# A graph network's mean and relation passes: one-hots and row scaling moved from VectorE to ScalarE

## What was changed

In the two passes ScalarE makes the one-hot: for each tile the square of (place of the edge minus column), then for the whole group relu(1 - square). ScalarE also scales the rows, one activation per tile with the factor of each partition. VectorE keeps the squares of the attributes, their sums, the reciprocals and the relation factors. The attributes of the mean pass are loaded into the same tile, right behind the gathered row, so that one activation of 192 columns scales both; the squared norm of a node moves from behind its features to before them. The attribute loads write two pieces of 64 floats per partition where they wrote one of 128.

```diff
@@ edge_pass
-        rows = m.sb("rows", [P, SLOTS, G, row_width])
+        beside = ATTR if scaled is not None and attributes is not None else 0
+        rows = m.sb("rows", [P, SLOTS, G, row_width + beside])
+        gathers = rows[:, :, :, 0:row_width]
+        if scaled is not None:
+            away = m.sb("away", [P, G, P])
...
-            attrs = m.sb("attrs", [P, SLOTS, G, ATTR])
+            attrs = rows[:, :, :, row_width:] if scaled is not None else m.sb("attrs", [P, SLOTS, G, ATTR])
+            squares = m.sb("squares", [P, G, ATTR])
...
-                    sp.dma_start(attrs[:, s, 2 * q:2 * q + 2, :].rearrange("p j f -> p (j f)"),
-                                 attributes[bass.ds(first, PAIR), :].rearrange("(p j) f -> p (j f)", p=P)
+                    sp.dma_start(attrs[:, s, 2 * q:2 * q + 2, :],
+                                 attributes[bass.ds(first, PAIR), :].rearrange("(p j) f -> p j f", p=P)
...
-                        nc.gpsimd.indirect_dma_start(rows[:, s, t, :], None, table,
+                        nc.gpsimd.indirect_dma_start(gathers[:, s, t, :], None, table,
...
@@ block.scalar
+                def mark(g, s, reused=True):
+                    if reused:
+                        act.wait_ge(summed, g - (SLOTS - 1))
+                        act.sem_inc(atick, 1)
+                    if since(g, 1):
+                        act.wait_ge(hot_made, g)
+                        act.sem_inc(atick, 1)
+                    for t in range(G):
+                        nc.scalar.activation(away[:, t, :], k.count[:], ACT.Square, scale=-1.0,
+                                             bias=rec[:, bass.ds(g * G + t, 1), 1:2].rearrange("p a w -> p (a w)")
+                                             ).then_inc(apart, 1)
+                    act.wait_ge(apart, g * G + G)
+                    act.sem_inc(atick, 1)
+                    nc.scalar.activation(hot[:, s], away[:], ACT.Relu, scale=-1.0, bias=1.0).then_inc(hot_made, 1)
+
+                def scale(g, s, b):
+                    act.wait_ge(scale_made, g + 1)
+                    act.sem_inc(atick, 1)
+                    if since(g, 2):
+                        act.wait_ge(summed, g - 1)
+                        act.sem_inc(atick, 1)
+                    for t in range(G):
+                        last = nc.scalar.activation(msg[:, b, t, :], rows[:, s, t, scaled:scaled + width], ACT.Copy,
+                                                    scale=tmp[:, b, 2, t, 0:1])
+                    last.then_inc(weighed, 1)
+
                 def body(g, s, u):
+                    if scaled is not None and not since(g, 1):
+                        act.wait_ge(made, 1)
+                        mark(0, 0, False)
+                        mark(1, 1, False)
...
                         nc.scalar.activation(tmp[:, s % 2, 1, :, 0:words], tmp[:, s % 2, 0, :, 0:words],
                                              func).then_inc(raised, 1)
+                    if scaled is not None:
+                        if ahead(g, 2):
+                            mark(g + 2, (s + 2) % SLOTS, since(g, 2))
+                        scale(g, s, s % 2)
                     if pair is not None and ahead(g, 2):
                         copy_out(g + 2, s % 2)
@@ block.vector
+            by_act = scaled is not None
...
-                if not since(g, 1):
+                if not since(g, 1) and not by_act:
                     mark(0, 0)
                     mark(1, 1)
...
+                if by_act and since(g, 2):
+                    v.wait_ge(weighed, g - 1)
+                    v.sem_inc(vtick, 1)
...
-                if ahead(g, 2):
+                if ahead(g, 2) and not by_act:
                     mark(g + 2, (s + 2) % SLOTS)
...
-                weigh(1, *given).then_inc(weighed, 1)
+                weigh(1, *given).then_inc(scale_made if by_act else weighed, 1)
@@ weigh_normed
-            c.step(nc.vector.tensor_mul(msg[:, :, FEAT:FEAT + ATTR], attrs, attrs), add)
-            c.step(nc.vector.tensor_reduce(tmp[:, 0, :, 0], msg[:, :, FEAT:FEAT + ATTR], AX, ALU.add), add)
-            return nc.vector.tensor_add(squares, squares, rows[:, :, FEAT:FEAT + 1])
+            c.step(nc.vector.tensor_mul(squared, attrs, attrs), add)
+            c.step(nc.vector.tensor_reduce(tmp[:, 0, :, 0], squared, AX, ALU.add), add)
+            return nc.vector.tensor_add(squares, squares, rows[:, :, 0:1])
         c.step(nc.vector.tensor_scalar(inv, tmp[:, 1, :, 0:1], 1e-12, None, ALU.max))
-        c.step(nc.vector.reciprocal(inv, inv))
-        nc.vector.tensor_mul(msg[:, :, 0:FEAT], rows[:, :, 0:FEAT], inv.broadcast_to([P, G, FEAT]))
-        return nc.vector.tensor_mul(msg[:, :, FEAT:FEAT + ATTR], attrs, inv.broadcast_to([P, G, ATTR]))
-    return weigh, 4
+        return nc.vector.reciprocal(inv, inv)
+    return weigh, 3
@@ weigh_relation
         c.step(nc.vector.tensor_mul(tmp[:, 1], tmp[:, 0], own))
-        c.step(nc.vector.tensor_reduce(tmp[:, 2, :, 0], tmp[:, 1], AX, ALU.add))
-        return nc.vector.tensor_mul(msg, rows, tmp[:, 2, :, 0:1].broadcast_to([P, G, FEAT]))
-    return weigh, 3
+        return nc.vector.tensor_reduce(tmp[:, 2, :, 0], tmp[:, 1], AX, ALU.add)
+    return weigh, 2
@@ gnn_kernel
-                    c.did(nc.vector.tensor_copy(wide[:, :, 0:FEAT], k.x[:]))
+                    c.did(nc.vector.tensor_copy(wide[:, :, 1:FEAT + 1], k.x[:]))
...
-                    c.step(nc.vector.tensor_reduce(wide[:, :, FEAT], square[:], AX, ALU.add))
+                    c.step(nc.vector.tensor_reduce(wide[:, :, 0], square[:], AX, ALU.add))
...
-                      row_width=FEAT + 1, attributes=edge_attr_64, func=ACT.Sqrt)
+                      row_width=FEAT + 1, attributes=edge_attr_64, func=ACT.Sqrt, scaled=1)
...
-                      pair=k.per_rel)
+                      pair=k.per_rel, scaled=0)
```

More of the change, by code:

```diff
@@ L1021, in edge_pass @@
 def edge_pass(nc, k, name, order, width, weigh, steps, *, index=None, table=None, stream=None, row_width=FEAT,
-              attributes=None, pair=None, func=None, words=1, counts=False, scatter=None):
+              attributes=None, pair=None, func=None, words=1, counts=False, scatter=None, scaled=None):
     with ExitStack() as ctx:
@@ L1072, in edge_pass @@
         told = m.sem("told")
+        apart, scale_made, parted = m.sem("apart"), m.sem("scale_made"), m.sem("parted")
         vtick, ptick, atick, etick, stick = (m.sem(x) for x in ("vtick", "ptick", "atick", "etick", "stick"))
@@ L1143, in _ @@
                 scatter_by_src(nc, k, pool, m, *scatter)
-        if pair is not None or func is not None:
+        if pair is not None or func is not None or scaled is not None:
             @block.scalar
@@ L1171, in _ @@
             pe.wait_ge(landed, 16)
+            pe.wait_ge(parted, 1)
             def turn(g, b):
@@ L1242, in _ @@
                                                     parts[:, :, q, :]))
+            v.sem_inc(parted, 1)
             start = c.n
+            by_act = scaled is not None
             def add(g, s, q, win):
@@ L1286, in body @@
                     v.sem_inc(vtick, 1)
-                given = (v, c, add_next, msg[:, b], rows[:, s], attrs[:, s] if attributes is not None else None, own,
+                if by_act and since(g, 2):
+                    v.wait_ge(weighed, g - 1)
+                    v.sem_inc(vtick, 1)
+                given = (v, c, add_next, squares[:] if attributes is not None else None if by_act else msg[:, b], rows[:, s], attrs[:, s] if attributes is not None else None, own,
                          rec[:, bass.ds(g * G, G), :], tmp[:, b])
@@ L1394, in weigh_normed, with weigh @@
 def weigh_normed(nc):
-    def weigh(stage, v, c, add, msg, rows, attrs, own, rec, tmp):
+    def weigh(stage, v, c, add, squared, rows, attrs, own, rec, tmp):
         squares, inv = tmp[:, 0, :, 0:1], tmp[:, 2, :, 0:1]
         if stage == 0:
-            c.step(nc.vector.tensor_mul(msg[:, :, FEAT:FEAT + ATTR], attrs, attrs), add)
-            c.step(nc.vector.tensor_reduce(tmp[:, 0, :, 0], msg[:, :, FEAT:FEAT + ATTR], AX, ALU.add), add)
-            return nc.vector.tensor_add(squares, squares, rows[:, :, FEAT:FEAT + 1])
+            c.step(nc.vector.tensor_mul(squared, attrs, attrs), add)
+            c.step(nc.vector.tensor_reduce(tmp[:, 0, :, 0], squared, AX, ALU.add), add)
+            return nc.vector.tensor_add(squares, squares, rows[:, :, 0:1])
         c.step(nc.vector.tensor_scalar(inv, tmp[:, 1, :, 0:1], 1e-12, None, ALU.max))
-        c.step(nc.vector.reciprocal(inv, inv))
-        nc.vector.tensor_mul(msg[:, :, 0:FEAT], rows[:, :, 0:FEAT], inv.broadcast_to([P, G, FEAT]))
-        return nc.vector.tensor_mul(msg[:, :, FEAT:FEAT + ATTR], attrs, inv.broadcast_to([P, G, ATTR]))
-    return weigh, 4
+        return nc.vector.reciprocal(inv, inv)
+    return weigh, 3
 def weigh_relation(nc, k):
```

## The program it belongs to

```python
# mean layer (row = src, col = dst)
msg = jnp.concatenate([x[row], edge_attr], axis=1)        # 128 + 64 features
msg = l2_normalize(msg, axis=1)
sums = segment_sum(msg, col, n_nodes)
agg = sums / jnp.maximum(counts, 1.0)[:, None]
out = l2_normalize(agg @ W.T + b, axis=1)
...
# relation layer, 8 relations
fr = src + n * rel
vals = 1.0 / segment_sum(ones, fr, r * n)[fr]
agg = segment_sum(vals[:, None] * node_emb[dst], fr, r * n).reshape(r, n, e)
out = relu(einsum('rij,rnj->ni', weights, agg))
```

## Baseline

| | before |
|---|---|
| median of 3 runs | 16707.89 us |
| lowest, highest | 16692.36, 16714.84 us |
| the profiled execution's own time | 16724.87 us |
| its span in the profile | 16723.3 us |
| busy: PE, DVE, ACT, POOL | 11062.8, 10762.7, 2084.0, 10215.7 us |

### One profiled run, no edit

One profiled execution on the slowest core, in us unless ns is written; L12 is line 12 of the kernel. 1 busy time (PEld: TensorE's weight loads), 2 busy tenths in 40 slices (PEclk: granted clock), 3 DMA queues, 4 the chain that ended last, 5 costly groups with the idle time before them and its releaser, 6 DMA issues. The chain is left out here.

```text
span 16723.3 us, 272979 instructions
## 1 busy us (share of the span) xinstructions
PE 11062.8 (66%) x65730; PEld 8184.6 (49%) x65731; DVE 10762.7 (64%) x25019; ACT 2084.0 (12%) x3440; POOL 10215.7 (61%) x9354
## 2 busy tenths in 40 slices
PE   0299999665699998772577778895444444655554
PEld 0144444564344444661566668895444443455553
DVE  7777777886677777886799993303555554344444
ACT  0011110221111111220333320000000000111110
POOL 3177777787577777884555550002777774577775
PEclk9999999998555556996899998897666665655555
DMA  2133333332233333331212116584333331322123
GB/s 32 38 109 108 109 109 108 100 107 77 80 109 109 108 108 101 107 107 43 74 80 82 80 77 193 186 280 130 71 70 70 71 70 37 98 50 50 50 50 46
DMA packets 973169, 1540.41 MB, mean 92 GB/s; under 512 B 428863, under 2 KB 619028, under 8 KB 972702
## 3 DMA queue, kind: packets, MB, share of 16 engines
q1 hardware_dynamic: 602574, 906.33, 17.6%
q0 software_dynamic: 283264, 472.18, 12.8%
q10 hardware_dynamic: 87120, 159.09, 2.5%
HBM read 1089.44 MB, written 443.79 MB: 92 GB/s over the span
## 5 line engine op out<-in xcount | busy, mean ns | idle before, releaser
L869 POOL DMA_INDIRECT maxima_rows<-gat_rows,maxima_slot_index x3456 | 3261.9, 944 | 1298.1 <-issue 965.6
L1136 POOL DMA_INDIRECT mean_rows<-nodes,mean_slot_index x1728 | 1906.8, 1103 | 2083.2 <-DMA mean_slot_index<-top_index 1556.9
L941 DVE TENSOR_REDUCE maxima_tile_best<-maxima_ps_z 128x4 f32<-128x512 f32 x3456 | 2341.5, 678 | 10.7 <-PE maxima_ps_z L922 9.8
L644 POOL DMA_INDIRECT rec_s<-top_sorted_s,top_index x1616 | 1972.2, 1220 | 558.8 <-issue 491.9
L1136 POOL DMA_INDIRECT relate_rows<-nodes,relate_slot_index x1728 | 1763.5, 1021 | 857.2 <-issue 525.9
L919 PE MATMUL maxima_ps_z<-top_ident,maxima_hide 128*128 128x512 bf16 x3456 | 2085.2, 603 | 182.2 <-issue 157.3
L922 PE MATMUL maxima_ps_z<-maxima_scores,top_pick 12*128 12x128 bf16 x13824 | 2081.5, 302 | 0.0
L1218 PE MATMUL mean_ps_sum<-mean_msg,mean_hot 128*128 128x192 f32 x3456 | 1071.1, 497 | 1473.2 <-DVE mean_msg L1405 1467.3
L922 PEld LDWEIGHTS maxima_ps_z<-maxima_scores,top_pick 12*128 12x128 bf16 x13824 | 1169.7, 125 | 1509.4 <-issue 1509.4
L1991 PE MATMUL build_ps<-build_col_hot,build_row_hot 128*128 128x128 f32 x8160 | 1410.7, 328 | 588.3 <-DVE build_col_hot L1938 435.5
L1218 PEld LDWEIGHTS mean_ps_sum<-mean_msg,mean_hot 128*128 128x128 f32 x3456 | 1000.6, 313 | 1543.7 <-issue 1543.7
(11 more groups left out here) (315 smaller groups left out, 16697.4 us busy)
## 6 DMA issues: line engine op xcount, KB each, us to landing
spread_chunks<-blocks SPq DMA_DIRECT2D x686, 448.0 KB, 4.1
gat_edges<-maxima_rows SPq DMA_DIRECT2D x432, 528.0 KB, 2.9
attend_rows<-gat_edges SPq DMA_DIRECT2D x432, 528.0 KB
blocks<-build_stage ACTq DMA_DIRECT2D x301, 512.0 KB, 2.6
maxima_rows<-gat_rows,maxima_slot_index POOLq DMA_INDIRECT x3456
mean_attrs<-in_edge_attr SPq DMA_DIRECT2D x864, 64.0 KB, 2.1
mean_rows<-nodes,mean_slot_index POOLq DMA_INDIRECT x1728
relate_rows<-nodes,relate_slot_index POOLq DMA_INDIRECT x1728
```

What stands on the lines that cost most here:

```text
L644: nc.gpsimd.indirect_dma_start(k.rec_s.rearrange("p t r -> (p t) r"), At(k.index[:, col:col + 1], 0), k.sorted["s"][:, col, :], None).then ...
L869: nc.gpsimd.indirect_dma_start(rows[:, s, t, :], None, k.gat_rows, At(slot_index[:, s, t:t + 1], 0)).then_inc(gathered[s], 16)
L941: nc.vector.tensor_reduce(tile_best[:, s % 2, t // 2, t % 2, :], ps_z[:, t % 4], AX, ALU.max).then_inc(reduced, 1)
L1136: nc.gpsimd.indirect_dma_start(rows[:, s, t, :], None, table, At(slot_index[:, s, t:t + 1], 0)).then_inc(gathered[s], 16)
```

## A guess before measuring

GpSimd's gathers were taken to bound both passes; removing their excess, 282 us plus 140 us, gives 422 us at most, taken as 400 us. Forecast 16,310 us, range 16,250 to 16,470 us.

## On the chip

Change in run time: -2.3%.

| | before | after |
|---|---|---|
| median | 16709.6 us (4 runs) | 16325.28 us (4 runs) |
| lowest, highest | 16692.36, 16714.84 us | 16316.29, 16337.2 us |
| ratio after / before | | 0.977 (95% interval 0.9759 to 0.9782) |
| the profiled execution's span | 16723.3 us | 16335.6 us |

What follows compares the result with a forecast made beforehand.

Steps and rivals of the forecast that it cites:

- the long VectorE operations: In both passes, VectorE's multiplications and comparisons of two SBUF operands shut GpSimd out until they end; one or two gathers per group held.
- What the path was: In both passes GpSimd sets the pace: eight gathers of 0.94 us plus 0.30 us issue, at least 9.9 us a group.
- The sum: Gather excess over 0.94 us leaves the path: 282 us in the mean pass, 140 us in the relation pass, 422 at most.
- the small VectorE operations that stay: Squares and small products left on VectorE may still hold some gathers, so 400 us was taken instead of 422 us.
- ScalarE's price: ScalarE's new work per group: about 6 us, 6.5 us with the relation pass's copies, below GpSimd's 9.9 us.
- The way to slower: Activations at twice the copy, table exchanges twice a group: mean pass 13.2 us a group, kernel about 17,130 us; slower 0.06.
- The later rows: Rows are scaled some 3 us later, harmless because four slots of rows lie between a gather and its reuse.
- The attributes, loaded in shorter pieces: Attributes arrive in pieces half as long; the gathers were claimed to stay ahead of them.

## Review

### Why the prediction was right

**The main cause.** In the mean and relation passes the issue of gathers by GpSimd sets the pace, and the change took away the VectorE operations that held those gathers. The mean gather went from 1103 to 944 ns in one pass and from 1021 to 943 ns in the other, 1728 times each: 276 + 133 = 409 us of GpSimd's time, of which 384 us appear in the kernel's time (16709.6 to 16325.28 us, ratio 0.977, 0.9759 to 0.9782). What holds a gather is a VectorE operation with both operands in SBUF: with the one-hots back on VectorE the kernel took 16569.34 us and the gathers 1050 and 974 ns; with the same one-hots on VectorE, but one operand moved to PSUM, 16331.58 us and 944 ns. And the kernel before, with all its work left on VectorE and only the column numbers and the row factors moved to PSUM, took 16316.39 us. So neither VectorE's shorter work nor ScalarE's part nor the new layout of the rows is the cause.

The Trainium skill says it in "SBUF — State Buffer", section "Who interferes with whom": a VectorE instruction with two SBUF inputs contends with a GpSimd instruction that reads SBUF, and one with at most one SBUF input, outside the two-port modes, does not. The runs with the one-hots back on VectorE agree, 1050 ns with both operands in SBUF and 944 with one in PSUM, for gathers that read their index from SBUF.

The prediction named the long VectorE operations as a whole. The trace of the kernel before shows which of them cost the time, and it isn't the longest. In its mean pass the scaling of the 1024 features took 1.26 us, but 212 of the 216 began within 0.04 us of a gather's start, and those gathers ran free; the scaling of the 512 attributes behind it, 0.68 us, caught the next gather:

```profile
13005.75 1.26 DVE L1404 TENSOR_TENSOR mean_msg<-mean_rows,mean_tmp 128x1024 f32<-128x1024 f32 x1
13005.76 0.94 POOL L1136 DMA_INDIRECT mean_rows<-nodes,mean_slot_index  x1 [0.30 <-issue]
13006.94 0.68 DVE L1405 TENSOR_TENSOR mean_msg<-mean_attrs,mean_tmp 128x512 f32<-128x512 f32 x1
13007.00 1.43 POOL L1136 DMA_INDIRECT mean_rows<-nodes,mean_slot_index  x1 [0.30 <-issue]
```

Counted over that pass, each held gather put down to the operation of two SBUF operands that ended 0.81 to 0.83 us before it, the one-hots held gathers for 171 us, the scaling of the attributes for 102, and the scaling of the features for 1.4; in the relation pass the row scaling held them for 100 us and the one-hots for 32.

**What the path was: right.** The prediction put the floor of a group at eight gathers of 0.94 us with 0.30 us of issue behind each, 9.9 us. After the change a group of the mean pass takes 9.99 us on average, and no gather of the two passes is longer than 986 ns (that one is the first of its pass, with no VectorE operation beside it).

**The sum: right in kind, and by some luck closer than its terms.** It priced the excess of the means over 0.94 us at 422 us; with 944 ns it is 275 + 133 = 408 us, the rest was rounding. That is what the gathers' busy time lost (409 us). It then took off 22 us for the small VectorE operations that stay and might still hold gathers. No row stood behind that term, and it measured nothing: no gather took more than 986 ns. That is a matter of place. In the group shown the squares of the attributes, 0.69 us with both operands in SBUF, begin 0.31 us after a gather's start (12700.49 against 12700.18) and are over before the next (12701.43); in the kernel before the same squares had held 11 gathers of 1728, 1.5 us in all. The microseconds between 409 and the 388 by which the profiled span shrank lie elsewhere: 9.8 us ahead of the mean pass, where the change alters next to nothing, 5.7 us between the passes and at the end, and 6 us in longer waits of the relation pass's last gathers for their index. So the forecast of 16,310 us came within 15 us of the measured median because a deduction of 22 us without a row behind it stood in for losses that the prediction hadn't seen; that much is luck.

The excess of the gathers accounts for each of the other runs within 18 us:

| kernel | gather in mean, relation pass (ns) | (excess over 944 ns) x 1728 | time above the kernel with one-hots on VectorE and an operand in PSUM (16331.58 us) |
|---|---|---|---|
| before | 1103, 1021 | 275 + 133 = 408 us | 390 us (16721.1 us on that chip) |
| one-hots back on VectorE | 1050, 974 | 183 + 52 = 235 us | 238 us |
| row scaling back on VectorE | 998, 1047 | 93 + 178 = 271 us | 268 us |
| before, two operands in PSUM | 944, 945 | 0 + 2 = 2 us | -15 us |

What is left over lies in part outside the two passes: the first gather of the mean pass comes at 11562.2 us in the last of these kernels and at 11586.5 us in the one that the others are measured against, with next to the same code ahead of it. Why is not shown.

**ScalarE's price: too low, without effect.** The prediction gave ScalarE about 6 us a group in the mean pass and 6.5 in the relation pass, from copies of 128 columns at 268 ns. By its busy time over the 216 groups it takes 6.6 and 7.0 us. In the mean pass one square takes 388 ns and one scaling of 192 columns 438, but eight in a row take 2.44 and 2.85 us, 0.31 and 0.36 us each, because they overlap. The Trainium skill ("ScalarE: Activation LUTs", section "What ACT_TABLE_LOAD costs") gives 280 ns and 0.833 ns per element for an activation with a per-partition operand, which makes an estimate of 387 and 440 ns for these; the trace agrees. The way to slower, table loads twice a group and activations at twice the copy, did not come: the trace has two table loads before and after, both ahead of the two passes, and 6.6 and 7.0 us stay below the 10 us that GpSimd needs.

**The later rows: right.** The prediction expected the scaled rows some 3 us later, without effect on the gathers. In the mean pass the first matmul of a group used to begin 6.4 us after the group's first VectorE operation (13001.61 to 13008.01) and now begins 9.2 us after it (12700.49 to 12709.70), while the next gathers follow at 0.30 us of issue. The attributes, loaded in shorter pieces, hold nothing up either: at all 216 groups of the mean pass VectorE's first operation waits last for the gathered rows (1457.0 us in all).

### What to carry to other kernels

Where GpSimd's gathers set the pace, compare their mean with their shortest duration: the excess, times their number, is what VectorE operations of two SBUF operands may be costing (here 408 us by the means, 384 measured). Moving the work to another engine is one remedy; putting the small operand, a row of columns or a factor per row, into PSUM is a lighter one, and here it gained as much. How much such an operation costs depends on where it begins against the gathers, and not on its length alone, so moving only some of the work can make a pass slower than it was, as the relation pass was with the scaling alone on VectorE (1047 ns against 1021).

### What the runs showed of the hardware that was not expected

A held gather ends a fixed time after the VectorE operation that held it, whatever its own start. With the one-hots back on VectorE it was 0.82 us in one group of the mean pass (one-hot over at 12709.12 + 1.22 = 12710.34, gather over at 12711.16); with the scaling of 1536 elements back, 0.81 us (12709.20 and 12710.01); with that of the relation pass, 0.82 us (15510.24 and 15511.06). Over the traces of all six kernels every gather of the two passes that took more than 990 ns ended 0.81 to 0.83 us after the end of a VectorE operation with two SBUF operands. So it loses what is left of the operation when it has run about 0.13 us (0.94 - 0.81), and no more.

The other way round VectorE loses little. A gather that began 0.07 us ahead of the scaling of 1536 elements (12707.37 against 12707.44) ran free, and the scaling took 1.76 us, as the shortest of the 216 did (1757 ns). In the mean passes of this kernel and of the kernel before, a gather that began within 0.035 us after such a scaling still ran free, and the scaling took up to 0.07 us longer (1757 to 1825 ns here; 1224 to 1292 ns for 1024 elements in the kernel before). The one-hots of the kernel before held gathers that began 0.016 us after them. So at an operation's very start either may go first, and a VectorE operation that comes second waits some hundredths of a microsecond, not the gather's 0.94 us.
